# Experts of a token-mixer, attention and mixture-of-experts tower: router by a block-diagonal weight, the high part of x taken by ScalarE, and a new order of the expert sweep

## The chip, the cores and the metric

The kernel runs on one core of a Trainium2 chip. The metric is the device time in microseconds (us) of one execution; a run's figure is the median of several executions.

## What is computed

Token ids of 128 sequences of 128 tokens go through three layers with residuals. The part that the change touches is the third, a mixture of 8 experts of which every token uses two:

```python
h = _L0_tok_ref(x, ...)
h = h + _L0_attn_ref(_layernorm(h), ...)          # 4 heads of 64
h = h + _L0_ffn_ref(_layernorm(h), gamma, beta, Wr, br, W1, b1, W2, b2)

# _L0_ffn_ref, D = 64, H = 128, DOUT = 64, E = 8, K = 2
xn = (x - mu) * rsqrt(var + EPS) * gamma + beta
logits = einsum('bsd,de->bse', xn, Wr) + br
top_vals, top_idx = top_k(logits, K)
w = softmax(top_vals)
w_full = einsum('bsk,bske->bse', w, one_hot(top_idx, E))
for e in range(E):
    h = gelu(einsum('bsd,dh->bsh', xn, W1[e]) + b1[e], approximate=False)
    y = y + (einsum('bsh,hd->bsd', h, W2[e]) + b2[e]) * w_full[..., e, None]
```

The two layer norms in front of the experts are merged into one. All arithmetic is float32; the first expert layer is done with operands that are split into a high and a low float32r part.

## The kernel before, in words

The 128 sequences are cut into 32 groups (`NG`) of 4 (`GB`), so a group is 512 tokens. Two sweeps run one after the other, both software-pipelined by hand. Each engine has its own program: `step(k, par)` issues what it does in step k of the attention sweep, `expert_step(k, par)` what it does in step k of the expert sweep, for groups k, k-1, k-2 and k-3 at once. `sweeps` (L260) calls them: the first steps written out, steps 4 to 29 in a loop of two steps a turn, the last ones written out. The order inside a step is the order of the calls; every dependence is a semaphore wait (`ge`, `wait_ge`). `b_...` semaphores count the expert sweep, `bpe_...` those that TensorE raises.

An expert step k does, per engine:

- TensorE (`expert_step`, L638): for each of four pairs of experts of group k-2 a **first layer** (`first_layer`, L626): six matmuls of 512 columns, high x high, low x high and high x low, each for the two halves of the partitions, into two PSUM banks of L. Between them for each of four sequences of group k-3 a **second layer** (L654): 16 matmuls of 64 x 64, which the profile counts as 32 float32 passes, into one bank of Y. Also `turn_x` (L511, four transposes of the normalised x of group k-1 into `Dp`, a bank of psM), `logits` (L522, four matmuls with the 64 x 8 router weight `wr_f`, counted as 8 passes), the transpose of the token weights (L663), and the weighted biases (L666).
- ScalarE (L770): eight `Gelu` (L778), `scale_x` (L715, which makes `xT` from `Dp`), one `Tanh`, one copy.
- VectorE (L1110): the layer norm (`ln_sum`, `ln_mean`, `ln_square_sum`, `ln_variance`, `ln_normalise`), `x_high` (L984, a copy of `xT` rounded to float32r, `xhi`), `x_low` (L990), the router's twelve small instructions on 128 x 32 (`route_logits` to `route_hot2`), and for each sequence a `mix` (L934, second layer times token weight) and a `mix_sum` (L942, sum over the experts).
- GpSimd (L408): centring and squaring (`squares`), the output bias of attention (`add_output_bias`), the token weights (L417 to L431, ending in `wfull`), the inverse deviation (L382).

The waits that matter: a first layer waits for the `Gelu` that frees its banks; a second layer waits for the `mix` of two sequences before (`b_prod`); `mix` waits for the second layer; the transpose at L663 waits for `wfull` (`b_w`); `route_logits` waits for `logits`; `handover` (L668) lets TensorE wait for the whole of attention (`s_exp`, `s_pt`, `s_on`) before expert step 2. Of the expert sweep, the first layer norms and the first routing are put between the last attention steps (the `at(k, NG, NG + 1)` lines).

Of the kernel before, what the change touches and what calls it, by code (L numbers as in the profile page):

```python
# [26 lines left out]
F32 = mybir.dt.float32  # L27
# [9 lines left out]
E, H = 8, 128  # L37
# [28 lines left out]
def build_program(nc, x, x_pad, emb_ext, w_in_t, b_oah, w_qkv, w_out_t, b_out, gamma, beta, w_r, b_r,  # L66
                  w1, b1_t, w2, b2, out):
    with ExitStack() as ctx:
# [56 lines left out]
        wr_f = sb("wr_f", [C, E])  # L125
# [81 lines left out]
        s_b2z, s_w_in_zero = sem("b2z"), sem("w_in_zero")  # L207
# [30 lines left out]
        LOOP_B = (4, 30)  # L238
        HALVES = (0, 64)
        FFN_LOADED = 16 * (10 + GB)  # L240
# [79 lines left out]
        def _(pool):  # L320
# [9 lines left out]
            pool.memset(b2_diag[:], 0.0).then_inc(s_b2z, 1)  # L330

# [32 lines left out]
            def squares(k, par):  # L364

                if at(k, 0):
                    pool.wait_ge(s_xn, NG)
                pool.wait_ge(b_nmean, k + 1)
                ge(pool, b_xn, k - 1)
                pool.tensor_tensor(xc[par][:], resid[:, bass.ds(k * GB, GB), :],  # L370
                                   nmean[par][:].unsqueeze(2).broadcast_to([T, GB, C]), ALU.add).then_inc(b_xc, 1)
                ge(pool, b_vsum, k - 1)
                pool.wait_ge(b_xc, k + 1)
                pool.tensor_tensor(sq[par][:], xc[par][:], xc[par][:], ALU.mult).then_inc(b_sq, 1)

            def add_output_bias(k):
                dst = resid[:, bass.ds(k * GB + GB, GB), :]
                pool.tensor_tensor(dst, dst, b_out_bc[:].unsqueeze(1).broadcast_to([T, GB, C]), ALU.add).then_inc(b_biased, 1)

            def inverse_deviation(k, par):  # L380
                pool.wait_ge(b_var, k + 1)
                pool.tensor_tensor(rstd[par][:], var[par][:], minus_half[:, 0:GB], ALU.pow).then_inc(b_rstd, 1)  # L382

            def step(k, par):
# [4 lines left out]
                if at(k, NG):  # L389
                    pool.wait_ge(s_h1, 6)  # L390
                    for g in range(3):
                        add_output_bias(g - 1)
                if at(k, NG, NG + 1):
                    squares(k - NG, par)
# [8 lines left out]
                if at(k, NG, NG + 1):  # L403
                    inverse_deviation(k - NG, par)
# [3 lines left out]
            def expert_step(k, par):  # L408
                opp = 1 - par
                if live(k):  # L410
                    squares(k, par)
                if live(k + 1):
                    add_output_bias(k)
                if live(k - 2):

                    g = k - 2
                    pool.wait_ge(b_th, g + 1)  # L417
                    pool.tensor_tensor(whalf[par][:], th[par][:], half[:], ALU.mult).then_inc(b_whalf, 1)
                    pool.wait_ge(b_whalf, g + 1)
                    ge(pool, b_hmul, g - 1)  # L420
                    pool.tensor_tensor(wfirst[par][:], whalf[par][:], half[:], ALU.add).then_inc(b_wfirst, 1)
                    pool.wait_ge(b_hot2, g + 1)
                    pool.tensor_tensor(hdif[par][:], hot1[par][:], hot2[par][:], ALU.subtract).then_inc(b_hdif, 1)
                    pool.wait_ge(b_hdif, g + 1)
                    pool.wait_ge(b_wfirst, g + 1)
                    pool.tensor_tensor(hmul[par][:], hdif[par][:],
                                       wfirst[par][:].unsqueeze(2).broadcast_to([T, GB, E]), ALU.mult).then_inc(b_hmul, 1)
                    ge(pool, b_prod, 4 * (g - 1))
                    ge(pool, bpe_wT, g - 1)
                    pool.wait_ge(b_hmul, g + 1)  # L430
                    pool.tensor_tensor(wfull[par][:], hmul[par][:], hot2[par][:], ALU.add).then_inc(b_w, 1)  # L431
                if live(k):
                    inverse_deviation(k, par)
# [7 lines left out]
        def _(pe):  # L441
# [69 lines left out]
            def turn_x(g, r):  # L511
# [4 lines left out]
                ge(pe, b_xT, g)  # L516
# [5 lines left out]
            def logits(g, r):  # L522
# [67 lines left out]
            def step(k, par):  # L590
# [12 lines left out]
                if at(k, NG + 1):  # L603
                    turn_x(0, opp)
# [11 lines left out]
                if at(k, NG + 1):  # L616
                    logits(0, opp)
# [8 lines left out]
            def first_layer(g, p, r):  # L626

                n = GB * g + p
                if p == 0:
                    pe.wait_ge(b_xs, g + 1)  # L630
# [6 lines left out]

            def expert_step(k, par):  # L638
                opp = 1 - par
                for b in range(GB):  # L640

                    if live(k - 2):
                        first_layer(k - 2, b, par)
                    if b == 1 and live(k - 1):
                        turn_x(k - 1, opp)

                    if live(k - 3):
                        g = k - 3
                        if b == 0:
                            pe.wait_ge(b_gelu, 8 * (g + 1))  # L650
                        ge(pe, b_prod, 4 * g + b - 1)
                        for e in range(E):
                            for t in HALVES:
                                last = pe.matmul(Y[b % 2][t:t + 64].rearrange("p (c e) -> p e c", e=E)[:, e, :],  # L654
                                                 hT[opp][:, e, place(e % 2, b) * T + t:place(e % 2, b) * T + t + 64], w2_sb[:, e, :],
                                                 start=True, stop=True)
                        last.then_inc(bpe_y, 1)
                    if b == 2 and live(k - 1):
                        logits(k - 1, opp)
                    if b == 2 and live(k - 2):  # L660
                        pe.wait_ge(b_w, k - 1)
                        ge(pe, b_xT, k if live(k - 1) else 0)
                        pe.transpose(Wb[0:GB * E, 256:256 + T], wfull[par][:], ident[:]).then_inc(bpe_wT, 1)  # L663
                    if b == 3 and live(k - 2):
                        pe.wait_ge(b_wT, k - 1)
                        pe.matmul(Wb[:, 0:GB * C], wT[par][:], b2_diag[:], start=True, stop=True).then_inc(bpe_yb, 1)  # L666

            def handover():  # L668
                pe.wait_ge(s_exp, B)
                pe.wait_ge(s_pt, B)  # L670
# [6 lines left out]
        def _(act):  # L677
# [11 lines left out]
            act.dma_start(wr_f[:], w_r).then_inc(s_ld_ffn, 16)  # L689
# [511 lines left out]
```

## Time and profile before

| | us |
|---|---|
| median of 3 runs (lowest, highest) | 740.33 (739.32, 740.76) |
| the profiled execution, its own time | 740.13 |
| its span, first to last instruction | 738.4 |
| attention sweep and set-up | up to about 397 |
| expert sweep with its hand-over | about 397 to 738.4 |

The profile is of one execution. Its own time is 1.7 us above its span, and 0.2 us under the median of the runs. Engines: PE is TensorE, DVE VectorE, ACT ScalarE, POOL GpSimd.
### The profile page before, as it was taken

What the parts mean: (1) busy time and instruction counts of PE and PEld (TensorE: products, weight loads), DVE (VectorE), ACT (ScalarE), POOL (GpSimd) and SP (SyncE); (2) the same over time, 40 slices, a digit from 0 to 9 for tenths busy, and PEclk for the clock granted to TensorE, in tenths of its full rate; (3) what the DMA queues carried; (4) which work ended last, traced back from release to release, by engine and by line L of the source; (5) the groups of instructions that cost most, each with busy time, mean ns of one, the idle gap of its engine ahead of it and who ended that gap; (6) DMA issues with size and microseconds to landing.
All of it is one profiled execution on the core that took longest, in us unless ns stands there. A gap on an engine that the chain in (4) does not pass through costs nothing.

```text
span 738.4 us, 28399 instructions
## 1 busy us (share of the span) xinstructions
PE 689.6 (93%) x9601; PEld 514.6 (70%) x9601; DVE 617.3 (84%) x2015; ACT 480.5 (65%) x1155; POOL 302.4 (41%) x570
## 2 busy tenths in 40 slices
PE   1689999999999999999987999999999999999997
PEld 0466776776776776776765677777777777777775
DVE  2468888888888888888765699999999999999987
ACT  0078788788887887887885455655556555565552
POOL 1245344344344344344366244444444334444320
PEclk9999999999999999999996799999999999999999
DMA  5211111111111111111000000000000000000001
GB/s 116 63 44 45 42 42 44 38 44 45 36 44 45 36 44 44 36 44 30 3 1 1 10 10 14 14 14 14 7 14 14 14 12 10 14 14 14 9 16 24
DMA packets 45330, 20.77 MB, mean 28 GB/s; under 512 B 40530, under 2 KB 41170, under 8 KB 45298
## 3 DMA queue, kind: packets, MB, share of 16 engines
q1 hardware_dynamic: 42914, 19.67, 10.6%
q10 hardware_dynamic: 2336, 0.54, 0.4%
q8 instruction: 19, 0.31, 0.2%
q0 software_dynamic: 48, 0.13, 0.1%
q14 instruction: 13, 0.11, 0.0%
HBM read 16.04 MB, written 4.29 MB: 28 GB/s over the span
## 4 chain that ended last, share of the span: by engine, by line
PE 76%; DVE 7%; issue 6%; ACT 6%; POOL 3%; DMA 1%; SPq 1%; DVEq 0%; ACTq 0%; POOLq 0%
PE psO L654 18%; PE psT L635 8%; PE psT L494 8%; PE psS L635 8%; PE psS L485 7%; ACT prob L705 5%; PE psO L507 5%; PE psM L575 4%; PE psM L531 4%; PE psM L666 3%; DVE nmax L858 3%; PE psM L519 3%; PE psM L555 2%; PE psM L564 2%; DVE xn L1055 2%
## 5 line engine op out<-in xcount | busy, mean ns | idle before, releaser
L654 PEld LDWEIGHTS psO<-w_sb,hT 128*64 128x64 f32 x4096 | 130.5, 138 | 40.4 <-issue 25.8
L705 ACT ACTIVATE prob<-psS,nmax 128x128 f32<-128x128 f32 x512 | 139.5, 383 | 22.5 <-DVE nmax L858 22.5
L654 PE MATMUL psO<-w_sb,hT 128*64 128x64 f32 x4096 | 148.1, 226 | 0.3 <-DVE prod L939 0.3
L778 ACT ACTIVATE hT<-psT,b_sb 128x512 f32<-128x512 f32 x128 | 87.2, 682 | 82.7 <-PE psT L635 82.7
L778 ACT ACTIVATE hT<-psS,b_sb 128x512 f32<-128x512 f32 x128 | 81.1, 684 | 59.4 <-PE psS L635 59.2
L858 DVE TENSOR_REDUCE nmax<-psS 128x4 f32<-128x512 f32 x128 | 86.5, 678 | 14.5 <-PE psS L485 14.5
L507 PE MATMUL psO<-u,probT 128*64 128x65 f32 x2048 | 88.1, 228 | 9.9 <-ACT probT L713 5.5
L949 DVE TENSOR_REDUCE yout<-prod 128x64 f32<-128x576 f32 x128 | 95.7, 748 | 1.4
L507 PEld LDWEIGHTS psO<-u,probT 128*64 128x64 f32 x2048 | 71.6, 138 | 32.7 <-issue 18.2
L939 DVE TENSOR_TENSOR prod<-psO,wfull 128x512 f32<-128x512 f32 x128 | 87.9, 687 | 3.5 <-PE psO L654 3.5
L713 ACT COPY probT<-psT 128x512 f32<-128x512 f32 x128 | 78.2, 613 | 16.1 <-PE psT L494 15.9
L494 PE MATMUL psT<-ident,prob 128*128 128x128 f32 x512 | 77.3, 284 | 7.0 <-ACT prob L705 3.7
L494 PEld LDWEIGHTS psT<-ident,prob 128*128 128x128 f32 x512 | 54.2, 141 | 32.6 <-ACT prob L705 20.0
L370 POOL TENSOR_TENSOR xc<-resid,nmean 128x256 f32<-128x256 f32 x32 | 19.6, 614 | 129.7 <-DVE nmean L963 129.7
L397 POOL TENSOR_TENSOR var<-moments,eps_ln 128x4 f32<-128x4 f32 x32 | 6.5, 204 | 156.7 <-DVE moments L1047 156.7
L485 PE MATMUL psS<-z,xt 64*128 64x256 f32 x512 | 70.3, 391 | 0.0
L1055 DVE TENSOR_SCALAR xn<-resid,moments,rstd 128x64 f32 (+1 forms) x160 | 55.9, 414 | 16.9 <-POOL rstd L400 16.9
L485 PEld LDWEIGHTS psS<-z,xt 64*128 64x128 f32 x512 | 49.3, 189 | 21.6 <-issue 14.8
L348 POOL TENSOR_TENSOR heads<-onorm 128x256 f32<-128x256 f32 x64 | 46.6, 728 | 32.5 <-DVE onorm L868 28.7
L868 DVE TENSOR_TENSOR onorm<-psO,rden 128x512 f32<-128x512 f32 x64 | 44.3, 692 | 4.7
L850 DVE SCALAR_TENSOR_TENSOR rel<-ids,key,causal 128x128 bf16<-128x128 int32 x128 | 38.7, 344 | 8.9 <-DMA ids<-x_ids 8.8
L734 ACT COPY z<-psM 128x512 f32<-128x512 f32 x32 | 18.8, 586 | 33.6 <-PE psM L575 33.6
(140 smaller groups left out, 1283.0 us busy)
## 6 DMA issues: line engine op xcount, KB each, us to landing
ids<-x_ids SPq DMA_DIRECT2D x32, 256.0 KB, 3.3
pe_rows<-table SPq DMA_DIRECT2D x128, 48.0 KB, 1.8
out<-yout SPq DMA_DIRECT2D x32, 128.0 KB, 2.0
qkv<-w_qkv SPq DMA_DIRECT2D x2, 192.0 KB, 3.4
w_f<-w ACTq DMA_DIRECT2D x2, 128.0 KB
w_sb<-w ACTq DMA_DIRECT2D x1, 256.0 KB
table<-emb_tab SPq DMA_DIRECT2D x1, 96.0 KB, 3.9
x_int<-x_ids SPq DMA_DIRECT2D x1, 64.0 KB, 1.8
```

The costliest lines, as they stand in the source:

```text
L485: last = pe.matmul(S[r][:, 2 * q * T:2 * (q + 1) * T], xt[par][half:half + C, tok:tok + T], z[par][half:half + C, own:other + 1:other - ow ...
L494: last = pe.transpose(PT[q][:, h * T:h * T + T], prob[q][:, h, :], ident[:])
L507: last = pe.matmul(O[q][t:t + 64, h * (C + 1):(h + 1) * (C + 1)], probT[q][:, h, t:t + 64], u[par][:, b, h, :], start=True, stop=True)
L635: done = pe.matmul(banks[d][:], w[half:half + C, p, :], x[r][half:half + C, :], start=first, stop=last)
L654: last = pe.matmul(Y[b % 2][t:t + 64].rearrange("p (c e) -> p e c", e=E)[:, e, :], hT[opp][:, e, place(e % 2, b) * T + t:place(e % 2, b) * ...
L705: last = act.activation(prob[q][:, 2 * p + r, :], S[r][:, (2 * q + p) * T:(2 * q + p + 1) * T], ACT.Exp, bias=nmax[r][:, q, p:p + 1])
L713: act.copy(probT[q][:], PT[q][:].rearrange("p (h i) -> p h i", h=HEADS)).then_inc(s_pt, 1)
L778: act.activation(hT[par][:, e, :], L[e % 4][:], ACT.Gelu, bias=b1_sb[:, e:e + 1]).then_inc(b_gelu, 1)
L858: dve.tensor_reduce(nmax[r][:], S[r][:].rearrange("p (q h j) -> p q h j", q=2, h=2), AX.X, ALU.max, negate=True).then_inc(s_nmax, 1)
L939: dve.tensor_tensor(prod[r][:, b, :, 0:E], Y[q][:].rearrange("p (c e) -> p c e", e=E), wfull[r][:, b, :].unsqueeze(1).broadcast_to([T, C, ...
L949: dve.tensor_reduce(yout[r][:, b, :], prod[r][:, b], AX.X, ALU.add).then_inc(b_final, 1)
L1055: last = dve.tensor_scalar(xn[par][:, slot, :], resid[:, bass.ds(k * GB + b, 1), :].rearrange("p o c -> p (o c)"), moments[par][:, b, 0:1] ...
```

## The change

- The router weight is laid twice on a diagonal of a 128 x 16 tile (`wr_diag`, filled with zeros by GpSimd, loaded by two DMAs). `logits` then takes two sequences at once: 2 matmuls over 128 rows with 16 columns in place of 4 over 64 rows with 8.
- `xhi` is made by ScalarE from `Dp`, by a second activation behind the one that makes `xT`; VectorE's copy goes.
- TensorE: two first layers in a row, two second layers in a row, transposes, two first layers, logits, weights, two second layers, biases.
- The other engines' steps are put in a new order. VectorE sums the last two sequences of a group one step later (`mix_sum(k - 4, 2)`, `mix_sum(k - 4, 3)`), so the sweep gets further steps at its end; the layer norm's sum moves a step ahead.
- The hand-over: the expert steps -2 to 2 stand whole behind the attention steps 30 to 34, in place of single pieces between their instructions; TensorE waits for attention's last `onorm` (`s_on`) only after expert step 2.

```diff
-        wr_f = sb("wr_f", [C, E])
+        wr_diag = sb("wr_diag", [128, 2 * E])
...
-            steps(attention_step, LOOP_A[1], NG + 3)
+            for k in range(LOOP_A[1], NG + 3):
+                attention_step(k, k % 2)
+                if k >= NG + EARLY:
+                    expert_step(k - NG, k % 2)
             handover()
-            steps(expert_step, 2, LOOP_B[0])
+            steps(expert_step, 3, LOOP_B[0])
             looped(eng, expert_step, LOOP_B)
-            steps(expert_step, LOOP_B[1], NG + 3)
+            steps(expert_step, LOOP_B[1], NG + LATE + 1)
...
-                for i in range(GB):
-                    last = pe.matmul(Lg[:, i * E:(i + 1) * E], xT[r][0:C, i * T:i * T + T], wr_f[:],
+                for i in range(0, GB, 2):
+                    last = pe.matmul(Lg[:, i * E:(i + 2) * E], xT[r][:, i * T:i * T + T], wr_diag[:],
                                      start=True, stop=True)
...
+                if live(k - 2):
+                    first_layer(k - 2, 0, par)
+                    first_layer(k - 2, 1, par)
+                if live(k - 3):
+                    second_layer(k - 3, 0, opp)
+                    second_layer(k - 3, 1, opp)
+                if live(k - 1):
+                    turn_x(k - 1, opp)
...
+            def take_x_high(g, r):
+                act.wait_ge(bpe_d, g + 1)
+                ge(act, bpe_l1, 4 * (g - 1))
+                act.activation(xhi[r][:], Dp[:], ACT.Identity, scale=gamma2[:], bias=beta2[:]).then_inc(b_xhi, 1)
...
-                dve.tensor_copy(xhi[r][:], xT[r][:]).then_inc(b_xhi, 1)
...
+                if live(k - 2):
+                    half_gap(k - 2, par)
+                    first_weight(k - 2, par)
+                    hot_difference(k - 2, par)
+                if live(k + 2):
+                    add_output_bias(k + 2)
+                if live(k - 2):
+                    spread_weight(k - 2, par)
+                    all_weights(k - 2, par)
```

Three places in the programs, as they stand. First TensorE in a whole expert step, before (psS and psT rows are first layers, psO second layers, `wr_f` the logits):

```order
L654 MATMUL psO<-w_sb,hT 64x64 x16
L635 MATMUL psT<-xhi,w_hi 128x512 x2
L635 MATMUL psT<-xhi,w_lo 128x512 x2
L635 MATMUL psT<-xlo,w_hi 128x512 x2
L519 MATMUL psM<-ident,xn 128x128 x4
L654 MATMUL psO<-w_sb,hT 64x64 x16
L635 MATMUL psS<-xhi,w_hi 128x512 x2
L635 MATMUL psS<-xhi,w_lo 128x512 x2
L635 MATMUL psS<-xlo,w_hi 128x512 x2
L654 MATMUL psO<-w_sb,hT 64x64 x16
L531 MATMUL psM<-wr_f,xT 128x8 x4
L663 MATMUL psM<-ident,wfull 32x128
```

and now:

```order
L655 MATMUL psT<-xhi,w_hi 128x512 x2
L655 MATMUL psT<-xhi,w_lo 128x512 x2
L655 MATMUL psT<-xlo,w_hi 128x512 x2
L666 MATMUL psO<-w_sb,hT 64x64 x32
L540 MATMUL psM<-ident,xn 128x128 x4
L655 MATMUL psS<-xhi,w_hi 128x512 x2
L655 MATMUL psS<-xhi,w_lo 128x512 x2
L655 MATMUL psS<-xlo,w_hi 128x512 x2
L655 MATMUL psT<-xhi,w_hi 128x512 x2
L655 MATMUL psT<-xhi,w_lo 128x512 x2
L655 MATMUL psT<-xlo,w_hi 128x512 x2
L552 MATMUL psM<-wr_diag,xT 128x16 x2
```

First layers and second layers stand in twos, and the logits follow a first layer.

Second the way from the logits to the token weights. VectorE now, from the logits (`lg`) to the end of its step (`prod<-psO` is a `mix`, `yout` a `mix_sum`):

```order
L931 TENSOR_TENSOR lg<-psM,br_bc 128x32
L1042 TENSOR_TENSOR xlo<-xT,xhi 128x512
L937 TENSOR_REDUCE top<-lg 128x4
L1025 TENSOR_SCALAR var<-vsum 128x4
L942 TENSOR_TENSOR eq<-lg,top 128x32
L1001 TENSOR_REDUCE yout<-prod 128x64
L947 TENSOR_TENSOR rank<-eq,descend 128x32
L991 TENSOR_TENSOR prod<-psO,wfull 128x64x8
L951 TENSOR_REDUCE best<-rank 128x4
L1012 TENSOR_SCALAR nmean<-hsum 128x4
L956 TENSOR_TENSOR hot<-rank,best 128x32
L991 TENSOR_TENSOR prod<-psO,wfull 128x64x8
```

and GpSimd, a step before:

```order
L370 TENSOR_TENSOR xc<-resid,nmean 128x256
L374 TENSOR_TENSOR sq<-xc 128x256
L378 TENSOR_TENSOR resid<-resid,b_out_bc 128x256
L418 TENSOR_TENSOR whalf<-th,half 128x4
L421 TENSOR_TENSOR wfirst<-whalf,half 128x4
L423 TENSOR_TENSOR hdif<-hot 128x32
L426 TENSOR_TENSOR hmul<-hdif,wfirst 128x32
L431 TENSOR_TENSOR wfull<-hmul,hot 128x32
L382 TENSOR_TENSOR rstd<-var,minus_half 128x4
```

and now:

```order
L395 TENSOR_TENSOR rstd<-var,minus_half 128x4
L380 TENSOR_TENSOR xc<-resid,nmean 128x256
L387 TENSOR_TENSOR sq<-xc 128x256
L399 TENSOR_TENSOR whalf<-th,half 128x4
L404 TENSOR_TENSOR wfirst<-whalf,half 128x4
L408 TENSOR_TENSOR hdif<-hot 128x32
L374 TENSOR_TENSOR resid<-resid,b_out_bc 128x256
L413 TENSOR_TENSOR hmul<-hdif,wfirst 128x32
L420 TENSOR_TENSOR wfull<-hmul,hot 128x32
```

The attention bias has moved between two instructions of the token weights, and the inverse deviation to the head of the next step.

Third the hand-over on TensorE, before (L494 turns the last probabilities, L507 weighs with them):

```order
L485 MATMUL psS<-z,xt 128x256 x4
L531 MATMUL psM<-wr_f,xT 128x8 x4
L507 MATMUL psO<-u,probT 64x65 x16
L494 MATMUL psT<-ident,prob 128x128 x8
L507 MATMUL psO<-u,probT 64x65 x16
L635 MATMUL psS<-xhi,w_hi 128x512 x2
```

and now:

```order
L506 MATMUL psS<-z,xt 128x256 x4
L528 MATMUL psO<-u,probT 64x65 x16
L515 MATMUL psT<-ident,prob 128x128 x4
L540 MATMUL psM<-ident,xn 128x128 x4
L552 MATMUL psM<-wr_diag,xT 128x16 x2
L515 MATMUL psT<-ident,prob 128x128 x4
L528 MATMUL psO<-u,probT 64x65 x16
L655 MATMUL psS<-xhi,w_hi 128x512 x2
```

The first transposes and logits of the experts now stand between the last two turns of attention.

## Rows read from the trace of the kernel before

**Rows 1.** The page, busy time of each engine over the whole span.

```profile
PE 689.6 (93%) x9601; PEld 514.6 (70%) x9601; DVE 617.3 (84%) x2015; ACT 480.5 (65%) x1155; POOL 302.4 (41%) x570
```

**Rows 2.** Busy time by stretch: span, length, PE, PEld, DVE, ACT, POOL, clock, DMA.

```profile
500.00:550.00 50.00, 50.00 (x803) 37.62 (x802) 47.16 (x146) 28.70 (x54) 21.25 (x42) 1.00 0.06 13
```

**Rows 3.** Chain of waits in one steady step: start, length, engine, tile, line.

```profile
559.72 0.89 PE psS L635 x6
560.61 1.08 PE psO L654 x32
561.70 0.98 PE psM L531 x8
562.68 0.21 PE psM L663
...
564.87 0.62 PE psM L666 x2
...
568.35 0.58 PE psM L519 x4
```

**Rows 4.** Instructions in order of time, VectorE, two steady steps.

```profile
569.88 0.80 DVE L988 CAST xhi<-xT 128x512 fp32r<-128x512 f32 x1
570.60 0.17 DVE L927 TENSOR_REDUCE best<-rank 128x4 f32<-128x32 f32 x1
570.71 0.69 DVE L992 TENSOR_TENSOR xlo<-xT,xhi 128x512 fp32r<-128x512 f32 x1
...
571.42 0.68 DVE L939 TENSOR_TENSOR prod<-psO,wfull 128x512 f32<-128x512 f32 x1
572.03 0.41 DVE L968 TENSOR_REDUCE vsum<-sq 128x4 f32<-128x256 f32 x1
572.35 0.74 DVE L949 TENSOR_REDUCE yout<-prod 128x64 f32<-128x576 f32 x1
...
580.18 0.43 DVE L988 CAST xhi<-xT 128x512 fp32r<-128x512 f32 x1 [0.51 <-ACT xT L722]
```

**Rows 5.** Order of time, TensorE at the hand-over, at half clock; brackets: idle before.

```profile
397.49 0.79 PE L635 MATMUL psS<-xhi,w_hi 64*128 64x512 f32 x2 [1.30 <-DVE onorm L868]
...
400.34 1.11 PE L519 MATMUL psM<-ident,xn 128*128 128x128 f32 x4
...
408.75 0.79 PE L635 MATMUL psS<-xhi,w_hi 64*128 64x512 f32 x2
...
410.32 1.97 PE L654 MATMUL psO<-w_sb,hT 128*64 128x64 f32 x32
```

**Rows 6.** Order of time, TensorE, start of expert step 4 and of the last.

```profile
421.17 0.50 PE L635 MATMUL psS<-xhi,w_hi 64*128 64x512 f32 x2
...
728.72 3.23 PE L654 MATMUL psO<-w_sb,hT 128*64 128x64 f32 x96
```

**Rows 7.** Groups of instructions by line, ScalarE, from 440 us on.

```profile
L722 ACT ACTIVATE xT<-psM,beta,gamma 128x512 f32<-128x512 f32 x27 | 20.9, 776 | 0.0
```

**Rows 8.** Order of time, GpSimd, one steady step.

```profile
569.63 0.76 POOL L378 TENSOR_TENSOR resid<-resid,b_out_bc 128x256 f32 x1
...
571.58 0.25 POOL L423 TENSOR_TENSOR hdif<-hot 128x32 f32<-128x32 f32 x1
...
572.33 0.25 POOL L431 TENSOR_TENSOR wfull<-hmul,hot 128x32 f32<-128x32 f32 x1 [0.17 <-POOL hmul L426]
```

**Rows 9.** Order of time at the hand-over: ScalarE, and two router instructions of VectorE.

```profile
390.55 2.18 ACT L705 ACTIVATE prob<-psS,nmax 128x128 f32<-128x128 f32 x8 [3.43 <-DVE nmax L858]
...
391.79 0.19 DVE L895 TENSOR_TENSOR rank<-eq,descend 128x32 f32<-128x32 f32 x1
392.01 0.19 DVE L899 TENSOR_REDUCE best<-rank 128x4 f32<-128x32 f32 x1
```

**Rows 10.** Busy time by stretch where the granted clock falls and where it rises.

```profile
393.00:394.00 1.00, 0.64 (x4) 0.24 (x2) 0.90 (x3) 0.86 (x2) 0.07 (x1) 0.54 0.00 0
413.00:414.00 1.00, 1.00 (x9) 0.43 (x6) 0.99 (x5) 0.16 (x1) 0.00 (x0) 0.72 0.00 0
```

More of the change, by code:

```diff
@@ new lines, in centre, with squares @@
+            def centre(g, r):
+                pool.wait_ge(b_nmean, g + 1)
+                ge(pool, b_xn, g - 1)
+                pool.tensor_tensor(xc[r][:], resid[:, bass.ds(g * GB, GB), :],
+                                   nmean[r][:].unsqueeze(2).broadcast_to([T, GB, C]), ALU.add).then_inc(b_xc, 1)
+            def squares(g, r):
+                ge(pool, b_vsum, g - 1)
+                pool.wait_ge(b_xc, g + 1)
+                pool.tensor_tensor(sq[r][:], xc[r][:], xc[r][:], ALU.mult).then_inc(b_sq, 1)
@@ L409, in expert_step @@
                 opp = 1 - par
+                if live(k - 1):
+                    inverse_deviation(k - 1, opp)
                 if live(k):
+                    centre(k, par)
                     squares(k, par)
-                if live(k + 1):
-                    add_output_bias(k)
                 if live(k - 2):
[L416 to L433, printed above, removed]
+                    half_gap(k - 2, par)
[6 more added lines that the diff above has]
+                    all_weights(k - 2, par)
             def handover():
@@ L628, in first_layer @@
                 n = GB * g + p
+                if at(g, 0) and p == 0:
+                    pe.wait_ge(s_exp, B)
+                    pe.wait_ge(s_pt, B)
                 if p == 0:
@@ L636, in first_layer, with second_layer @@
                 done.then_inc(bpe_l1, 1)
+            def second_layer(g, b, r):
+                if b == 0:
+                    pe.wait_ge(b_gelu, 8 * (g + 1))
+                ge(pe, b_prod, 4 * g + b - 1)
+                for e in range(E):
+                    tok = place(e % 2, b) * T
+                    for t in HALVES:
+                        last = pe.matmul(Y[b % 2][t:t + 64].rearrange("p (c e) -> p e c", e=E)[:, e, :],
+                                         hT[r][:, e, tok + t:tok + t + 64], w2_sb[:, e, :], start=True, stop=True)
+                last.then_inc(bpe_y, 1)
@@ L638, in expert_step, with turn_weights, weigh_biases @@
+            def turn_weights(g, r):
+                pe.wait_ge(b_w, g + 1)
+                ge(pe, b_xhi, g + 2 if live(g + 1) else 0)
+                pe.transpose(Wb[0:GB * E, 256:256 + T], wfull[r][:], ident[:]).then_inc(bpe_wT, 1)
+            def weigh_biases(g, r):
+                pe.wait_ge(b_wT, g + 1)
+                pe.matmul(Wb[:, 0:GB * C], wT[r][:], b2_diag[:], start=True, stop=True).then_inc(bpe_yb, 1)
             def expert_step(k, par):
                 opp = 1 - par
[L640 to L666, printed above, removed]
@@ L688, in _ @@
             act.dma_start(br_bc[:], b_r.partition_broadcast(128)).then_inc(s_ld_ffn, 16)
-            act.dma_start(wr_f[:], w_r).then_inc(s_ld_ffn, 16)
+            act.wait_ge(s_wr_zero, 1)
+            for d in range(2):
+                act.dma_start(wr_diag[d * C:d * C + C, d * E:d * E + E], w_r).then_inc(s_ld_ffn, 16)
             for d in range(2):
@@ L768, in step, with activate, squash_gap @@
                     exps(2 * a + 1, 1)
+            def activate(g, e, r):
+                act.wait_ge(bpe_l1, 4 * g + e // 2 + 1)
+                if e % 2 == 0:
+                    ge(act, bpe_y, 4 * (g - 1))
+                act.activation(hT[r][:, e, :], L[e % 4][:], ACT.Gelu, bias=b1_sb[:, e:e + 1]).then_inc(b_gelu, 1)
+            def squash_gap(g, r):
+                act.wait_ge(b_gap, g + 1)
+                ge(act, b_whalf, g - 1)
+                act.activation(th[r][:], gap[r][:], ACT.Tanh, scale=0.5).then_inc(b_th, 1)
@@ L1136, in expert_step @@
                 if live(k - 3):
-                    mix(k - 3, 1, opp)
+                    mix_sum(k - 3, 0, opp)
+                if live(k + 1):
+                    ln_sum(k + 1, opp)
                 if live(k):
```

208 lines of the change are left out of this document (101 added, 107 removed).

## The prediction

> **What bounds the kernel now.** I read the page's busy times first, then the busy times by stretch, then the chain of waits in one expert step, then each engine in order of time. Over the span TensorE is busy 93%, VectorE 84% [rows 1]. In a stretch of the expert sweep the averages part: TensorE 50.00 of 50 us, VectorE 47.16, ScalarE 28.70, GpSimd 21.25, at full clock [rows 2]. The chain of waits in that sweep is TensorE alone, piece on piece: per step four first layers of 0.89, four second layers of 1.08, logits 0.98, the weights' transpose 0.21, biases 0.62, `turn_x` 0.58 [rows 3], in sum 10.27. The step's measured length is that of VectorE's rows from one copy `xhi` to the next, 580.18 - 569.88 = 10.30 [rows 4]. So TensorE sets the step, and what shortens its own list shortens the step until VectorE, 0.5 behind, becomes the bound. Attention's steps are the same code before and after.
>
> **TensorE's step.** (a) Logits: 8 passes in 0.98, 0.1225 each [rows 3]. Half as many passes at the same price save 0.49. The price of a pass over 128 rows with 16 columns is in no row; the bounds are the old pass (save 0.49) and the transposes' 0.58 / 4 = 0.145 over 128 rows [rows 3] (save 0.40). I take 0.49, since the old logits are the same operation on the same 128 weight columns.
> (b) First layers in twos. A lone one costs 0.89 [rows 3], while the rows at half clock show both cases: one followed by a second layer 410.32 - 408.75 = 1.57, two in a row 400.34 - 397.49 = 2.85 [rows 5], so the second costs 1.28 and 0.29 is saved. At full clock this is 0.145 if it scales with the clock, and 0.29 if it is a fixed time. I take 0.20 for each of two pairs, nearer the lower end as the other costs of a pass scale too: 0.40 a step (bounds 0.29 and 0.58).
> (c) Second layers in twos. Three in a row last 3.23 to the end of the draining [rows 6], three alone 3 x 1.08 and some 0.07 of draining, 3.31. So a join saves 0.04; two joins, and I take 0.06 (0 to 0.08).
> Sum 0.95, a step of 10.305 - 0.95 = 9.355; bounds 9.15 and 9.62.
>
> **VectorE's step.** Of 10.30, 0.51 was a wait for `xT` and 570.60 - 569.88 = 0.72 the copy [rows 4]. Without both 9.07 remain, so it stays 0.28 below TensorE's new 9.355. This cover is thin: whatever VectorE loses beyond 0.28 a step lengthens the step. A place where it can lose is shown: the copy takes 0.80 beside GpSimd's bias add, which runs from 569.63 to 570.39 [rows 8], and 0.43 elsewhere [rows 4], so a neighbour can cost some 0.37. The change puts `ln_normalise`, which reads two SBUF tiles, close behind GpSimd's `centre` and `squares`, and the router's instructions beside the inverse deviation. The Trainium skill (SBUF — State Buffer, Who interferes with whom) speaks against this order: a VectorE instruction with two SBUF inputs and a GpSimd instruction that reads SBUF shut each other out, whichever comes second waits to the other's end. By that rule `ln_normalise` or a router instruction would wait, by an estimate from it, up to one GpSimd instruction a step, and the sum would be some 8 us less gain. My forecast takes the loss as within the 0.28; the other case stands among the rivals.
>
> **ScalarE and GpSimd.** `take_x_high` adds one activation like `scale_x`, 0.78 [rows 7], to an engine that is busy 28.70 of 50 [rows 2], between the fourth and the fifth Gelu; behind it waits Gelu 5, whose banks TensorE wants again a whole pair and two second layers later. Cost 0; without that cover at most 0.78 a step. GpSimd's work is only moved. The two router DMAs, the zero fill and its wait lie in the set-up, on queues that nothing waits for until the sweep's second step: 0. The sums that move a step later cost at the end: two `mix_sum` of 0.66 to 0.74 [rows 4] come behind the last second layer's start instead of before, partly where VectorE waited; I charge 0.2 (0 to 1.4).
>
> **The circle that could take the place.** The logits go to VectorE (`lg` to `hot2`, over the step's end), to GpSimd (`wfull`), and back to TensorE's transpose of the weights, which now stands right behind the next logits. So this way must fit in one step. VectorE's share is 9.07 without what lies between `hot2` and `lg`: two sums at 572.35 - 572.03 = 0.32, a mix and a `mix_sum` of about 0.61 and 0.66 [rows 4], leaving 7.16. GpSimd's is 572.58 - 571.58 = 1.00 and, new, the bias add of 0.76 in its middle [rows 8]. Sum 8.92 and a few hand-overs; spare about 0.3.
>
> **The hand-over.** Before, TensorE waits 1.30 for the last `onorm`, step 2 lasts 408.75 - 397.49 = 11.26 [rows 5], step 3 421.17 - 408.75 = 12.42 [rows 5, 6], both largely at half clock, granted from 393.5 to 413.5 [rows 10]. The change takes the 1.30 off the path and frees the last maxima from the experts' work, for which ScalarE waited 3.43 [rows 9]. It also puts `turn_x` and the logits of group 0, with their wait for ScalarE, before attention's last turn, and divides behind the routing on VectorE. Bounds: nothing; and, if step 2 ran at full clock (5) and step 3 in 10.30 (2.1), with the 1.30, some 8.4. I take 2.5, the wait and a little, since TensorE still has gaps there and I expect the clock to fall as before.
>
> **Sum.** Steps 4 to 33 stand between 421.17 and 728.72 [rows 6]: 307.55 us, 29 of full length and a short one. 29 x 0.95 = 27.6; the short one has joins alone, 0.46; hand-over 2.5; end -0.2. Together 30.3. The profiled execution's own 740.13 (0.2 under the median of the runs) becomes **709.8, say 710**. With the bounds of the step alone, 702 and 716.
>
> **Rivals.**
> 1. *VectorE, or the joins, hold the step near 9.75.* Either the joins save nothing (9.355 + 0.40), or VectorE loses about 0.7 to its neighbour and waits. For it: the 0.80 against 0.43 [rows 4]; against: two first layers in a row were seen to be cheaper [rows 5]. Gain 29 x 0.555 = 16.1, and 0.1, 2.5 and -0.2: **721.5**.
> 2. *The clock does not fall at the hand-over.* For it: waits of ScalarE and TensorE go there [rows 5, 9]. Against: the new order makes TensorE wait for `xn`, `xT` and a division in turn. Of the 8.4, 2.5 are in the forecast: **704**. The Trainium skill (TensorE: Matmul & The Clock Gate, The HAM clock gate) says that idleness brings the half clock and activity releases it; by that rule shorter gaps speak for this rival. The trace agrees as far as it goes: the fall at 393.5 [rows 10] follows the wait for the last maxima [rows 9], in which TensorE had little to do.
> 3. *Slower: the circle.* A router instruction that waits for its forerunner costs 392.01 - 391.79 = 0.22 [rows 9], one between other work 570.71 - 570.60 = 0.11 [rows 4]. If all eleven on the circle cost 0.22 (+1.2) and GpSimd's neighbours block twice by 0.37, it lasts 8.92 + 0.3 + 1.2 + 0.7 = 11.1, and so does the step: 29 x 0.8 = +23, -2.5: **761**. It makes the kernel slower from a circle of 10.4 on. Against: the order puts other work between nearly all of them.
> 4. *No change*: what TensorE no longer does comes back as its waits, a step of about 10.3 and nothing at the hand-over: **740**.
>
> **Chances.** Forecast 0.50, rival 1 0.25, rival 2 0.18, rival 3 0.04, rival 4 0.03. The range takes the forecast with the bounds of its step, rival 2 with somewhat less than its full gain lost, and rival 1: 700 to 722; it leaves out the last two and the tails. A difference within 0.2% is about what a measurement of this kernel cannot tell from none: faster 0.93, same 0.03, slower 0.04.
>
> **What would show it.** Right: steps of 9.3 to 9.4 with TensorE busy 50 of 50, `wr_diag` in 4 passes of about 0.12 each, two first layers in about 1.58, no `xhi` on VectorE and its remaining wait for the logits, half clock for some 20 us after the last turn of attention. Wrong: idle time on TensorE before the transpose of `wfull` (the circle) or before second layers (VectorE); VectorE busy without gaps; a first layer of 0.89 in a pair; a clock that stays at 1.00.

## The result and the profile after

The median of the changed kernel is 703.9 us (702.66 to 705.01, four runs) against 740.5 before on the same chip, a ratio of 0.9509 (95% interval 0.9493 to 0.9524). The profiled execution has a span of 702.7 us against 738.4, so 35.7 us went. The forecast was 710 with a range of 700 to 722. The time lies in it, in part by luck: two terms of the sum, the step and the hand-over, were wrong in opposite directions.

Busy time by stretch of the expert sweep, after (span, length, PE, PEld, DVE, ACT, POOL, clock, DMA), beside [rows 2]:

```profile
500.00:550.00 50.00, 50.00 (x899) 39.77 (x900) 49.67 (x160) 34.43 (x67) 22.46 (x48) 1.00 0.06 13
```

TensorE is busy all the time, as before, and VectorE now nearly so: 49.67 of 50, where it had 47.16. Whether TensorE's list or VectorE's sets the step can't be read from this row.

The chain of waits of one step, after (start, length, engine, tile, line), beside [rows 3]:

```profile
511.97 0.89 PE psS L655 x5
512.86 0.70 PE psT L655 x4
513.56 2.02 PE psO L666 x64
515.58 0.58 PE psM L540 x4
516.16 0.89 PE psS L655 x6
517.05 0.70 PE psT L655 x6
517.75 0.55 PE psM L552 x4
518.30 0.14 PE psM L674
518.44 2.02 PE psO L666 x64
520.46 0.62 PE psM L679 x2
521.08 0.89 PE psS L655 x6
```

The step lasts 521.08 - 511.97 = 9.11 and is TensorE's list without a gap. A piece of the chain runs from the end of the piece before it to its own end, so it holds what the border in front of it costs. A join is below a place where a layer follows one of its own kind. Piece by piece against before: two pairs of first layers 2 x 1.59 for 4 x 0.89 (0.38 less), two pairs of second layers 2 x 2.02 for 4 x 1.08 (0.28 less), logits 0.55 for 0.98 (0.43), the transpose of the weights 0.14 for 0.21 (0.07; 0.12 in other steps), the rest as before. That is 1.16 of the 1.19 by which the step of 10.30 became 9.11.

TensorE in order of time at the hand-over and at the last step, after (brackets: idle before, and what ended it), beside [rows 5, 6]:

```profile
391.80 0.59 PE L552 MATMUL psM<-wr_diag,xT 128*128 128x16 f32 x4 [1.02 <-ACT xT L758]
...
395.27 2.00 PE L528 MATMUL psO<-u,probT 128*64 128x65 f32 x32 [2.40 <-DVE onorm L920]
397.20 0.79 PE L655 MATMUL psS<-xhi,w_hi 64*128 64x512 f32 x2
...
402.61 1.12 PE L540 MATMUL psM<-ident,xn 128*128 128x128 f32 x4 [2.49 <-DVE xn L1036]
...
420.90 0.50 PE L655 MATMUL psS<-xhi,w_hi 64*128 64x512 f32 x2
...
693.02 3.10 PE L666 MATMUL psO<-w_sb,hT 128*64 128x64 f32 x96
```

Step 4 starts at 420.90 for 421.17 [rows 6], so the hand-over gave 0.27. From there to the last step's start it is 272.12 us for 307.55, a gain of 35.43, and from there to the end of the span 9.68 in both. The three sum to the 35.7. So nearly all of the gain is the length of the step.

The two engines that end the two long waits, after: VectorE, then GpSimd, in order of time.

```profile
392.43 0.19 DVE L931 TENSOR_TENSOR lg<-psM,br_bc 128x32 f32<-128x32 f32 x1 [2.38 <-PE psM L552]
394.13 0.20 DVE L917 RECIPROCAL rden<-psO 128x8 f32<-128x8 f32 x1
394.43 0.69 DVE L920 TENSOR_TENSOR onorm<-psO,rden 128x512 f32<-128x512 f32 x1
...
401.20 0.83 DVE L1034 TENSOR_TENSOR xn<-xc,rstd 128x256 f32<-128x256 f32 x1 [2.57 <-POOL rstd L395]
```

```profile
398.39 0.73 POOL L353 TENSOR_TENSOR heads<-onorm 128x256 f32<-128x256 f32 x1 [1.34 <-DVE onorm L920]
...
399.74 0.46 POOL L361 TENSOR_TENSOR resid<-resid,attn 128x128 f32<-128x128 f32 x1
400.15 1.02 POOL L395 TENSOR_TENSOR rstd<-var,minus_half 128x4 f32<-128x4 f32 x1
```

The division of the last pair but one (394.13) stands behind the first six routing instructions of group 0 (from `lg` at 392.43), which themselves wait for the logits. TensorE's last weighing waits 2.40 for it. Then the deviation of group 1 (400.15) stands behind the last addition of a pair, and the normalised x, which TensorE's second `turn_x` needs, waits for it. The busy times by stretch show what the granted clock did:

```profile
394.00:395.00 1.00, 0.00 (x0) 0.00 (x0) 0.90 (x4) 0.80 (x1) 0.00 (x0) 0.75 0.00 0
395.00:396.00 1.00, 0.73 (x14) 0.76 (x16) 0.12 (x1) 0.00 (x0) 0.73 (x1) 0.50 0.00 0
...
414.00:415.00 1.00, 1.00 (x24) 1.00 (x24) 0.83 (x3) 0.00 (x0) 0.15 (x1) 0.51 0.00 0
415.00:416.00 1.00, 1.00 (x20) 0.77 (x17) 1.00 (x3) 0.00 (x0) 0.77 (x2) 1.00 0.00 0
```

It fell to 1.2 GHz in the wait of 2.40 and came back to 2.4 GHz at 415, twenty us as before [rows 10].

### The profile page after: what moved, and what is told of

Read it like the earlier page. It is cut to its first block, busy times and chain, and to the rows that moved or that the text cites. A ratio compares the mean times of both kernels' runs of the same rounds, so it can differ in the third digit from the quotient of the medians.

```text
span 702.7 us, 28260 instructions
## 1 busy us (share of the span) xinstructions
PE 652.0 (93%) x9473; PEld 498.9 (71%) x9473; DVE 595.0 (85%) x1983; ACT 494.6 (70%) x1187; POOL 289.7 (41%) x571
## 4 chain that ended last, share of the span: by engine, by line
PE 70%; issue 9%; DVE 9%; ACT 5%; POOL 4%; DMA 1%; SPq 1%; DVEq 1%; ACTq 0%; POOLq 0%
PE psO L666 17%; PE psS L655 8%; PE psT L515 8%; PE psS L506 7%; PE psT L655 6%; PE psO L528 5%; PE psM L596 5%; ACT prob L741 4%; DVE xn L1111 3%; PE psM L679 3%; PE psM L540 3%; PE psM L552 2%; DVE nmax L910 2%; PE psM L576 2%; PE psM L585 2%
## 5 line engine op out<-in xcount | busy, mean ns | idle before, releaser
L666 PEld LDWEIGHTS psO<-w_sb,hT 128*64 128x64 f32 x4096 | 126.0, 139 | 16.5 <-issue 11.2
L666 PE MATMUL psO<-w_sb,hT 128*64 128x64 f32 x4096 | 134.8, 225 | 0.8 <-DVE prod L991 0.8
L813 ACT ACTIVATE hT<-psT,b_sb 128x512 f32<-128x512 f32 x128 | 80.4, 680 | 0.0
L395 POOL TENSOR_TENSOR rstd<-var,minus_half 128x4 f32<-128x4 f32 x32 | 32.6, 1019 | 46.6 <-DVE var L1025 42.9
L758 ACT ACTIVATE xT<-psM,beta,gamma 128x512 f32<-128x512 f32 x32 | 25.0, 780 | 25.4 <-PE psM L540 25.4
```

What stands on the lines that cost most here:

```text
L813: act.activation(hT[r][:, e, :], L[e % 4][:], ACT.Gelu, bias=b1_sb[:, e:e + 1]).then_inc(b_gelu, 1)
```

## The experiments

Ratios are to the kernel before on the same chip. "Step" is the distance of equal rows in the sweep.

**The router undone.** Four logits matmuls again.

```diff
-                for i in range(0, GB, 2):
-                    last = pe.matmul(Lg[:, i * E:(i + 2) * E], xT[r][:, i * T:i * T + T], wr_diag[:],
+                for i in range(GB):
+                    last = pe.matmul(Lg[:, i * E:(i + 1) * E], xT[r][0:C, i * T:i * T + T], wr_diag[0:C, 0:E],
```

> The changed kernel with one part undone: the logits are again four matmuls over 64 rows with 8 columns (8 passes, on one block of the diagonal weight), the rest as changed. Theory 1, TensorE's list sets the step of 9.11 and VectorE only follows: the step grows by what the 4 more passes cost, 0.98 - 0.55 = 0.43, to 9.54, over 29 steps 12.5 us and about 1 at the hand-over: 717 us, VectorE gets 0.4 of waits a step. Rival, VectorE (49.7 of 50 busy) sets the step and TensorE's pieces merely look dense: part of the 0.43 is hidden, a step of 9.2 to 9.3, 706 to 710 us.

Measured: 714.34 (710.84 to 715.49), ratio 0.9633 (0.9606 to 0.966); step 9.42, less than the 9.54 expected. The eight passes take 0.79 here, not the 0.98 of [rows 3], and the transpose behind them 0.21 in place of 0.14 (or 0.12). The window of the sweep:

```profile
500.00:550.00 50.00, 50.00 (x903) 41.80 (x899) 48.28 (x156) 34.79 (x65) 21.09 (x49) 1.00 0.06 13
```

TensorE sets the step, and the router is worth 0.31 of it. About 0.19 of the old 0.98 was the logits' place behind a second layer: the same passes behind a first layer cost 0.79. That is by the chain's cut, at the ends of the rows. Cut at the starts, the passes take 0.98 before and 0.88 here, and the pair of first layers ahead of them 1.50 in place of 1.59: the gain of the place is the same, but it is shared between neighbours.

**The second layers apart.** First layers stay in twos.

```diff
-                if live(k - 3):
-                    second_layer(k - 3, 0, opp)
-                    second_layer(k - 3, 1, opp)
...
+                    second_layer(k - 3, 0, opp)
+                    turn_x(k - 1, opp)
+                    second_layer(k - 3, 1, opp)
...
+                    second_layer(k - 3, 2, opp)
+                    turn_weights(k - 2, par)
+                    second_layer(k - 3, 3, opp)
```

> The changed kernel with TensorE's second layers one by one again (first, first, second, turn_x, second, first, first, logits, second, weights, second, biases); first layers stay in twos, all other engines as changed. If a join of two second layers saves what the changed trace shows, 2 x 1.08 - 2.02 = 0.14, two joins undone cost 0.28 a step: step 9.39, 29 x 0.28 = 8.1, some 712 us. If it saves the 0.03 that the prediction charged, the step is 9.17 and the time 705.6 us, and the step's extra gain lies elsewhere.

Measured: 723.58 (723.06 to 724.16), ratio 0.9771 (0.9755 to 0.9788), some 11 us above the higher of the two outcomes named; step 9.78. TensorE in order of time:

```profile
502.39 0.63 PE L540 MATMUL psM<-ident,xn 128*128 128x128 f32 x4 [0.26 <-DVE prod L1051]
502.94 1.15 PE L666 MATMUL psO<-w_sb,hT 128*64 128x64 f32 x32
504.03 0.50 PE L655 MATMUL psS<-xhi,w_hi 64*128 64x512 f32 x2
...
507.25 0.28 PE L674 MATMUL psM<-ident,wfull 128*32 128x128 f32 x1
507.47 1.15 PE L666 MATMUL psO<-w_sb,hT 128*64 128x64 f32 x32
```

A second layer by itself costs 504.03 - 502.94 = 1.09, two joined 2.02: a join is worth 0.14, two of them 0.28. The transpose costs 0.22 again. That makes 9.11 + 0.28 + 0.10 = 9.49; of the other 0.29, 0.26 are waits that this order brings (the first row's; TensorE is busy 48.69 of 50, so idle 0.26 a step). So the size of the join is read from the rows, not from this run's total.

**The high part of x on VectorE again.**

```diff
-                act.activation(xhi[r][:], Dp[:], ACT.Identity, scale=gamma2[:], bias=beta2[:]).then_inc(b_xhi, 1)
...
+                dve.tensor_copy(xhi[r][:], xT[r][:]).then_inc(b_xhi, 1)
```

> The changed kernel with one part undone: the high part of x is again a copy on VectorE, right ahead of x_low, and ScalarE's second activation is gone; all orders as changed. Theory 1, VectorE now has less than 0.1 of spare a step: the copy's 0.35 to 0.7 comes out nearly whole, a step of 9.4 to 9.7, 29 x 0.3 to 0.6, so 712 to 721 us, and VectorE becomes the bound with TensorE idle before second layers or the logits. Rival, VectorE fills its spare time with waits that look busy: 704 to 706 us.

Measured: 711.91 (709.08 to 714.2), ratio 0.9603 (0.958 to 0.9626); step 9.41. Window, and two casts in VectorE's order of time, with the row behind the first:

```profile
500.00:550.00 50.00, 49.21 (x867) 39.01 (x863) 49.55 (x161) 31.91 (x60) 21.28 (x49) 1.00 0.06 13
```

```profile
504.14 0.42 DVE L1040 CAST xhi<-xT 128x512 fp32r<-128x512 f32 x1
504.59 0.69 DVE L1042 TENSOR_TENSOR xlo<-xT,xhi 128x512 fp32r<-128x512 f32 x1
...
513.55 0.41 DVE L1040 CAST xhi<-xT 128x512 fp32r<-128x512 f32 x1
```

Now TensorE has gaps and VectorE is the bound: the chain of waits here is VectorE's rows alone. The cast takes 504.59 - 504.14 = 0.45 to the next row's start, and the row ahead of it 0.07 less than without it, so it adds 0.38. VectorE's list without it is 9.41 - 0.38 = 9.03, 0.08 under the step of the changed kernel. VectorE's idle time in the changed kernel says about the same: 0.33 of 50 us, 0.06 a step.

**Both undone: the new order alone.** The last two edits together.

> The new order alone: logits as four matmuls of 64 rows again and the high part of x again on VectorE, everything else as in the change. Undone one at a time each of the two gave a step of 9.42 (TensorE's list grew by 0.31 in the one, VectorE's by 0.34 in the other). Theory 1 (the two lists run beside each other and the longer one sets the step): 9.42 to 9.50, total 713 to 716. Rival (they are coupled by waits in every step, the logits wait for the cast and the cast for the turned x, so the two add up): 9.11 + 0.31 + 0.31 = 9.73, total 722.

Measured: 713.73 (711.19 to 715.59), ratio 0.9654 (0.9624 to 0.9683); the chain of waits again is TensorE alone:

```profile
508.81 0.79 PE psM L552 x8
509.59 0.21 PE psM L674
509.81 2.02 PE psO L666 x64
```

With its transpose at 500.18 a step before, the step is 9.41. The two lists run beside each other and the longer one sets the step. The new order alone gives 26 of the 36 us; the router alone or ScalarE's cast alone adds nothing on top that these runs can tell (711.91 and 714.34 beside 713.73), both together 10. The steps say it more sharply than the totals, 9.41 or 9.42 in all three: the totals also hold the hand-over, and the four executions of this kernel go from 711.19 at a mean granted clock of 0.991 to 715.59 at 0.985. Which of the moves on VectorE and GpSimd the new order needs was not tried.

**VectorE relieved.** This kernel leaves out the biases of the second layer and the residual (`add_base`), so its output lacks them, and each sum over the experts takes 8 terms in place of 9.

```diff
-                if live(k - 3):
-                    add_base(k - 3, opp)
```

> The changed kernel without VectorE's add of biases and residual (0.45 a step); the sums over experts then take 8 in place of 9 terms (0.06 less each), so the output lacks biases and residual. Theory 1, TensorE's list sets the step: the step stays 9.11, 703 to 704 us, and VectorE shows 0.6 to 0.7 of waits a step. Rival, VectorE sets it or both lean on each other: the step falls to 8.9 or less, 690 to 698 us.

Measured: 703.53 (699.9 to 704.19), ratio 0.9487 (0.9458 to 0.9515); step 9.07.

```profile
500.00:550.00 50.00, 50.00 (x900) 40.01 (x898) 46.77 (x155) 34.52 (x66) 22.21 (x49) 1.00 0.06 13
```

VectorE lost 3 of 50 us of work and the step 0.04. So in the changed kernel TensorE's list sets the step but for that 0.04, with VectorE's list 0.06 to 0.08 behind. Where TensorE loses the 0.04 isn't shown.

**The first layers apart, twice.** At first all four, the second layers joined:

```diff
-                    first_layer(k - 2, 0, par)
-                    first_layer(k - 2, 1, par)
...
+                    first_layer(k - 2, 0, par)
+                    second_layer(k - 3, 0, opp)
+                    second_layer(k - 3, 1, opp)
+                    first_layer(k - 2, 1, par)
...
+                    second_layer(k - 3, 2, opp)
+                    second_layer(k - 3, 3, opp)
+                    first_layer(k - 2, 3, par)
```

> The two second layers of a pair stay joined, but the four first layers are no longer in twos: the order of TensorE in a step is first 0, second 0 and 1, first 1, turning of x, first 2, logits, turning of weights, second 2 and 3, first 3, biases. Theory 1 (a first layer that does not follow another one pays about 0.19 us to get going, as in the chain of before, 0.89 against 0.70): the step goes from 9.11 to about 9.49, the thirty steps lose 11.4, total near 715. Rival (only the joins of the second layers and the shorter logits give anything; the 0.70 of the second first layer in the chain is the same work counted from a later point): within 2 us of 704. Third outcome: new waits between the engines, as when the second layers were pulled apart, where the list gave 0.38 a step and the step grew by 0.67: then up to 724, and PE busy under 50 of 50 in the window 500 to 550.

Measured: 808.74 (806.37 to 811.49), ratio 1.0919 (1.0895 to 1.0942), outside all three outcomes. GpSimd's first weight instruction, and TensorE, in order of time:

```profile
544.55 0.20 POOL L399 TENSOR_TENSOR whalf<-th,half 128x4 f32<-128x4 f32 x1 [6.75 <-ACT th L822]
...
558.72 0.28 PE L674 MATMUL psM<-ident,wfull 128*32 128x128 f32 x1 [1.47 <-POOL wfull L420]
...
571.66 0.29 PE L674 MATMUL psM<-ident,wfull 128*32 128x128 f32 x1 [1.07 <-POOL wfull L420]
```

The step is 571.66 - 558.72 = 12.94 here and goes from 11.8 to 13.5 in the loop of the sweep. ScalarE's `Tanh` for the token weights and its copy of x stand behind the Gelu of first layer 1, which comes some 2 us later. GpSimd's first weight instruction waits 5.2 to 6.8 for that `Tanh`, and TensorE's transpose waits for GpSimd's last. This is the circle of the prediction, entered on ScalarE's side. The window from 500 to 550 has a granted clock of 0.90, so part of the steps ran at half clock; what the waits cost and what the clock was not taken apart. The run says nothing of a join; so a second one undid one join where no data come later:

```diff
                     first_layer(k - 2, 2, par)
-                    first_layer(k - 2, 3, par)
                 if live(k - 1):
                     logits(k - 1, opp)
                 if live(k - 2):
+                    first_layer(k - 2, 3, par)
                     turn_weights(k - 2, par)
```

> One join undone, in a place where no engine gets its data later: the logits stand between the first layers 2 and 3 instead of behind them. Theory 1 (a first layer that does not follow another one costs TensorE 0.19 us more, a price of the list): the step goes from 9.11 to 9.30, PE stays busy 50.00 of 50, thirty steps lose 5.7, total 709 to 711. Rival (the 0.70 of a second first layer in the chain is an effect of how the records are cut; the joins of the first layers give nothing): step 9.11, total within 1.5 us of 704. Third outcome: the Gelu of the fourth first layer comes later and its second layer waits: step over 9.35.

Measured: 713.75 (713.04 to 715.2), ratio 0.9653 (0.9637 to 0.9669); PE 50.00 of 50, step 9.42. Chain of waits:

```profile
509.42 0.89 PE psS L655 x6
510.31 0.60 PE psM L552 x4
510.91 0.89 PE psT L655 x6
511.80 0.21 PE psM L674
```

By the chain the join is worth the 0.19 (0.89 for 0.70). That my total was missed by 3 us has its place too: the logits cost 0.60 for 0.55 in front of a first layer, and the transpose 0.21 for 0.14 behind one. What a piece costs depends on its neighbours, and I had counted one border of three; what the run measures by itself is the three together, 9.42 - 9.11 = 0.31.

**The hand-over, two moves.**

```diff
+                    if at(k, 1):
+                        divide(2 * NG - 2, 0)
                     route_logits(k - 1, opp)
...
+                    if at(k, NG + 2):
+                        inverse_deviation(1, 1)
                     add_pair(2 * (a - 1), (a - 1) * GB, 0)
```

> The change with two instructions groups moved at the hand-over and nothing else: VectorE's division of the last pair but one goes ahead of the first routing step of group 0, and GpSimd's deviation of group 1 goes ahead of the last two additions of pairs. Theory 1 (these two stand behind the waits of 2.40 and 2.57 at the hand-over): both waits shrink under 1, step 4 starts 3 to 6 us sooner than 420.9, total 698 to 701. Rival (the order of the other engines holds TensorE as long, and the clock falls for as long as before): within 1.5 us of 704.

Measured: 698.32 (696.75 to 699.46), ratio 0.9437 (0.9419 to 0.9454). TensorE in order of time:

```profile
396.65 0.66 PE L542 MATMUL psM<-ident,xn 128*128 128x128 f32 x4 [0.68 <-DVE xn L1038]
...
402.06 0.40 PE L676 MATMUL psM<-ident,wfull 128*32 128x128 f32 x1 [2.61 <-POOL wfull L420]
```

The 2.40 is gone, the 2.49 is 0.68, and a wait of 2.61 for the token weights is new. The clock stayed at 2.4 GHz until 401.4 and was at 1.2 GHz to 408.2. By the medians, two instruction groups that stood in the wrong place had taken 5.6 us. The waits of TensorE differ by 2.40 + 2.49 - 0.68 - 2.61 = 1.60 of them; that the rest is the clock, at 1.2 GHz for 7 us in place of 20, is an estimate from these numbers.

**The hand-over written out by hand**, twice: expert steps 1 and 2 and the last attention step in one list an engine.

```diff
+            def bridge():
+                ln_normalise(0, 0)
+                ln_square_sum(1, 1)
+                ln_variance(1, 1)
+                divide(B // 2 - 2, 0)
...
+                x_low(0, 0)
+                divide(B // 2 - 1, 1)
+                for stage in (route_logits, route_top, route_equal, route_rank, route_best, route_hot,
```

> The change with the three steps between the attention and the experts written out by hand in another order on every engine: VectorE does the last two divisions of the attention ahead of the whole routing of group 0, GpSimd does the deviation of group 1 ahead of the last two additions of pairs, ScalarE copies the last turned pair ahead of the copy of x. The steps after it are as in the change. Theory 1 (the hand-over gained only 0.27 of the forecast 2.5 because the last division, 2.40 before the last turn but one, and the deviation of group 1, 2.57 before the second turning of x, stand behind routing and additions): the four first layers of group 0 start near 394 to 396 instead of 397.2, step 4 starts 3 to 9 us sooner than 420.9, total 695 to 701. Rival (the hand-over is bound by the half clock that any gap there brings, whatever the order): the waits go but the clock still falls for 20 us, and the total stays within 1.5 us of 704.

Measured: 695.45 (694.9 to 695.96), ratio 0.9401 (0.9385 to 0.9416). The first layers of group 0 start at 393.04, and the clock was at 1.2 GHz only from 400.5 to 403.9, after 1.31 of waiting for the token weights. So in the next kernel the routing goes ahead of the last division, the weights ahead of the last addition, and the sum and the mean for group 3's layer norm to the end of VectorE's list:

```diff
                 x_low(0, 0)
-                divide(B // 2 - 1, 1)
                 for stage in (route_logits, route_top, route_equal, route_rank, route_best, route_hot,
                               route_rest, route_top2, route_equal2, route_rank2, route_best2, route_hot2):
                     stage(0, 0)
+                divide(B // 2 - 1, 1)
```

> The hand-ordered hand-over once more, with the routing of group 0 ahead of the last division on VectorE and the five weight operations of GpSimd ahead of the last addition of a pair and of an addition of the bias. In the hand-over before this one TensorE was idle from 398.2 to 399.5 and busy for 0.45 of 2 us there, and its clock stood at 0.50 to 0.73 from 400 to 403.6. Theory 1 (the fall follows that idle stretch, which is the wait for the weights of group 0): the weights come 1.3 to 1.8 us sooner, the wait of 1.31 goes, the clock does not fall at all, and total is 692 to 693.6. Rival (the clock falls at the change of the work whatever the gap): the wait goes, the fall stays, total 694 to 695.5.

Measured: 694.39 (693.68 to 695.64), ratio 0.9391 (0.9375 to 0.9407). Windows and TensorE's order of time:

```profile
399.00:400.00 1.00, 0.18 (x1) 0.00 (x0) 1.00 (x3) 1.00 (x4) 0.92 (x2) 1.00 0.00 0
400.00:401.00 1.00, 0.94 (x4) 0.59 (x6) 0.93 (x6) 1.00 (x3) 0.92 (x3) 1.00 0.02 8
```

```profile
400.06 0.69 PE L697 MATMUL psM<-b_diag,wT 32*128 32x256 f32 x2 [0.88 <-DVE xlo L1079]
...
404.81 0.63 PE L558 MATMUL psM<-ident,xn 128*128 128x128 f32 x4 [0.47 <-DVE prod L1084]
```

In the profiled execution the clock doesn't fall at all, as expected, but two shorter waits (0.88, 0.47) are new, so the span is only 1.0 shorter than the one before, and the intervals of the two overlap. The total missed the 692 to 693.6 of theory 1; it lies among the totals of the rival, whose mechanism, a fall whatever the gap, is not what the trace shows. Two of the other three executions have a lower mean granted clock (0.996 and 0.994 for 0.998) and are 0.9 and 1.7 us longer, so there the clock may have fallen. Both kernels with the hand-over written out beat the changed kernel by some 8 to 10 us; their steady step is the same 9.11.

## Why the prediction was right, and where it was wrong

- **The bound**: right. TensorE's list sets the step before and after; taking work from VectorE alone gave 0.04 a step.
- **(a) the logits**: 0.49 forecast, 0.43 read. A pass over 128 rows costs 0.55 / 4 = 0.1375, near the bound taken from the transposes. And the old 0.98 held some 0.19 of its place: undone in the new order, the router gave back 0.31, 0.24 in the logits and 0.07 in the transpose.
- **(b) the joins of the first layers**: right. 0.20 forecast for each, 0.19 read, and 0.19 of the 0.31 in the kernel that undid one.
- **(c) the joins of the second layers**: wrong in size, 0.06 forecast, 0.28 read. The step that failed is reading the price off 3.23 for three in a row [rows 6], as if that row held no wait. The third of the three waits for the `mix` of the first. In the trace of before, this `mix`, and the busy times by stretch around its end:

```profile
730.06 0.68 DVE L939 TENSOR_TENSOR prod<-psO,wfull 128x512 f32<-128x512 f32 x1
```

```profile
730.55:730.65 0.10, 0.10 (x10) 0.10 (x4) 0.10 (x1) 0.00 (x0) 0.00 (x0) 1.00 0.00 0
730.65:730.80 0.15, 0.15 (x6) 0.02 (x3) 0.10 (x1) 0.00 (x0) 0.00 (x0) 1.00 0.04 10
730.80:730.90 0.10, 0.10 (x3) 0.10 (x4) 0.02 (x1) 0.00 (x0) 0.00 (x0) 1.00 0.74 174
```

The `mix` ends at 730.74, and TensorE's weight loads (PEld) stand still around it, 0.02 busy of 0.15, with full work on both sides. At the price found after, a second layer in front of another 2.02 - 1.08 = 0.94, three without a wait would last 2 x 0.94 + 1.08 and 0.07 of draining, 3.03. So some 0.20 of the 3.23 was a wait. The same three take 3.10 now (693.02).

- **The transpose of the weights**: a term that the sum lacked, 0.07 to 0.09, since it now stands behind the logits.
- **The step**: 9.355 forecast with 9.15 as the lower bound, 9.11 measured, so it fell out of its own bounds. The 0.245 missed are worth 29 x 0.245 = 7.1 us. The 702 and 716 that the prediction gives for these bounds are those of the span; beside its 710 they would be 704 and 717.5.
- **VectorE**: it stayed below TensorE, as forecast, by less than forecast. Its floor was put at 9.07, and the run with the cast shows about 9.03. The cover was 0.06 to 0.08, not 0.28, since the step came down further. The Trainium skill (SBUF — State Buffer, Who interferes with whom) says that a VectorE instruction with two SBUF inputs and a GpSimd instruction that reads SBUF shut each other out. By that rule the prediction estimated a loss of some 8 us. It didn't occur: `ln_normalise` at L1034 has a mean of 415 ns over 28 steps after, and 415 before. That is no case against the rule, as the two hardly meet: GpSimd's squaring ends at 504.48 and `ln_normalise` starts at 504.59. At the hand-over they meet, as the rule would have it: there `ln_normalise` takes 0.83 (401.20) beside GpSimd's centring. One meeting of the sweep cost nothing: `rank`, with two SBUF inputs, starts at 501.97 in the inverse deviation's row (501.25 to 502.27) and the next row follows after 0.10, as after the second `rank` of the step (0.09), which has no GpSimd beside it. The ends of GpSimd's rows are rough, so this one stays open.
- **The circle**: right for this order, TensorE doesn't wait for `wfull` in the steady steps. That it was near is shown by the kernel with the cast on VectorE, where the transpose waits 0.16 to 0.19 a step for it, and by the order whose steps took 11.8 to 13.5.
- **The hand-over**: wrong, 2.5 forecast, 0.27 measured. The step that failed is a term put at nothing: I counted the old wait of 1.30 as gained and named that TensorE would now wait for `xn`, `xT` and a division, but gave these no price. They took 2.49, 1.02 and 2.40. The clock fell for some 20 us, as forecast. (The fall of before lies at 393.1 by the mean of 0.54 in [rows 10], not at 393.5.)
- **The end**: -0.2 forecast, 0 measured.
- **Rival 2** gave 704, which is the time measured, by a mechanism that didn't take place: the clock fell. The sum was 30.3 for a gain of 35.7 in spans: +7.4 in the steps, -2.2 at the hand-over, +0.2 at the end. What rival 2 described is what the last kernel shows, where the clock stays at 2.4 GHz: 694.

## What to carry to other kernels

Price a piece of a matmul list by two rows in which it has the neighbours that it will have, since here the same eight passes cost 0.79 or 0.98 and the same transpose 0.12 or 0.21. When two engines' lists are nearly equal, shorten both or expect nothing from either. At a hand-over between two pipelined sweeps, follow each engine's order for what the bound engine waits for next: two groups in the wrong place cost 5.6 us, by estimate most of it through the clock that fell in the wait.

## What the runs showed of the hardware

- Here a sequence of matmuls paid at its borders: a first layer 0.19 more where it doesn't follow another, a second layer 1.09 alone and 1.01 in a pair, each at full clock.
- The granted clock at four hand-overs, in the profiled executions: 1.2 GHz for 20 us with waits of TensorE of 2.40 and 2.49, for 7 us with one of 2.61, for 3.4 us with one of 1.31, and 2.4 GHz throughout in the last kernel, whose waits from 391 us on are under 1. By the Trainium skill (TensorE: Matmul & The Clock Gate, The HAM clock gate) idleness brings the half clock and activity releases it; these runs agree, as each fall lies in or just behind a wait and each rise in work without gaps. The length of one wait does not decide by itself: in all four kernels TensorE waits 1.40 or 1.41 some us earlier (until 389.69 in the changed kernel), and the clock stays at 2.4 GHz.
